# Attention scores as bf16 products of three-part splits, and part of the head sum moved from VectorE to TensorE

**Profile.** The page is one execution under the profiler, slowest core; times in us unless marked ns, Lnnn a source line. Parts: engine busy times, 40 slices in busy tenths (PEclk is TensorE's granted clock), DMA queues, the critical chain, the costliest instruction groups (busy, mean ns, idle before and its releaser), DMA issues. The chain is left out here.

```text
span 2195.5 us, 40718 instructions
## 1 busy us (share of the span) xinstructions
PE 1960.6 (89%) x9638; PEld 1252.9 (57%) x9638; DVE 1723.4 (78%) x4069; ACT 1633.7 (74%) x5239; POOL 1266.2 (58%) x2137
## 2 busy tenths in 40 slices
PE   4999999999989999999999587758996899999996
PEld 2455555555555555555555455325663577777775
DVE  4799999899999999999998333446886677777774
ACT  3688888888888888888887223249992688888884
POOL 2466767676767666767776433226884554444440
PEclk9799999999999999999999698768998999999999
DMA  1000000000000000000000311011222000000000
GB/s 46 1 1 4 1 20 4 3 12 9 4 3 19 2 5 12 9 4 1 16 4 1 119 58 57 6 31 62 102 96 94 1 1 1 1 1 1 1 1 20
DMA packets 30509, 45.93 MB, mean 21 GB/s; under 512 B 9352, under 2 KB 21904, under 8 KB 29952
## 3 DMA queue, kind: packets, MB, share of 16 engines
q1 hardware_dynamic: 29008, 40.52, 5.9%
q0 software_dynamic: 1248, 2.59, 0.4%
HBM read 39.34 MB, written 5.32 MB: 20 GB/s over the span
## 5 line engine op out<-in xcount | busy, mean ns | idle before, releaser
L405 ACT ACTIVATE a_prob<-a_scores,a_negmax 128x256 f32<-128x256 f32 x1536 | 704.8, 477 | 129.2 <-DVE a_negmax L506 105.9
L506 DVE TENSOR_REDUCE a_negmax<-a_scores 128x2 f32<-128x512 f32 x768 | 521.0, 679 | 70.5 <-PE a_scores L628 54.9
L628 PE MATMUL a_scores<-a_km,a_qT 32*128 32x512 f32 x1536 | 440.3, 652 | 17.0 <-issue 8.5
L639 PE MATMUL a_heads<-a_prob,a_diag 128*128 128x256 f32 x1536 | 402.5, 396 | 43.8 <-DVE a_acc L514 41.7
L639 PEld LDWEIGHTS a_heads<-a_prob,a_diag 128*128 128x128 f32 x1536 | 277.3, 193 | 191.8 <-issue 97.3
L308 POOL TENSOR_TENSOR a_diag<-ident,a_rowinv 128x256 f32<-128x256 f32 x384 | 244.2, 636 | 180.4 <-DVE a_rowinv L547 172.7
L405 ACT ACTIVATION_READ_ACCUMULATOR a_prob<-a_scores,a_negmax 128x1 f32 x1536 | 321.6, 209 | 0.0
L628 PEld LDWEIGHTS a_scores<-a_km,a_qT 32*128 32x128 f32 x1536 | 116.9, 186 | 143.4 <-issue 110.3
L1374 DVE TENSOR_TENSOR_SCAN c_state<-c_decay,c_psD 128x1024 f32<-128x1024 f32 x64 | 146.1, 2285 | 34.4 <-PE c_psD L1477 23.1
L1238 POOL TENSOR_TENSOR c_du<-c_state,c_c_row 128x1024 f32<-128x1024 f32 x64 | 151.3, 2365 | 33.7 <-DVE c_state L1374 24.3
L1819 ACT ACTIVATE d_prob<-d_psS,d_bias,d_inv 128x128 f32<-128x128 f32 (+1 forms) x256 | 122.2, 487 | 27.4 <-DVE d_bias L1953 26.9
(11 more groups left out here) (286 smaller groups left out, 4202.8 us busy)
## 6 DMA issues: line engine op xcount, KB each, us to landing
c_c_row<-c_rows SPq DMA_DIRECT2D x32, 512.0 KB, 3.7
a_w<-in_a_w SPq DMA_DIRECT2D x12, 256.0 KB, 2.6
b_w<-in_b_w SPq DMA_DIRECT2D x1, 2816.0 KB, 15.0
a_rows<-in_a_rows SPq DMA_DIRECT2D x12, 128.0 KB, 2.0
b_w<-in_b_w SPq DMA_DIRECT2D x1, 1536.0 KB, 18.1
d_wqkv<-in_d_wqkv SPq DMA_DIRECT2D x2, 768.0 KB, 6.1
b_rows_in<-in_b_blank SPq DMA_DIRECT2D x1, 1518.0 KB, 9.3
b_packed<-b_rows_in SPq DMA_DIRECT2D x5, 264.0 KB, 4.0
```

The lines of the kernel that those rows point to most:

```text
L405: ins = a.activation(prob[part % RING][:, c, :], psS[part % 2][:, c, :], ACT.Exp, bias=negmax[part % 2][:, c:c + 1], accum_out=rowsum[part ...
L506: v.tensor_reduce(negmax[part % 2][:, hs], psS[part % 2][:, hs, :], AX.X, ALU.max, negate=True).then_inc(s["negmax_ready"], 1)
L628: p.matmul(psS[part % 2][:, h * BH:(h + 1) * BH, :], qT[u][rows, t * P:(t + 1) * P], km[u][rows, c:c + BH, :], start=True, stop=True)\
L639: ins = p.matmul(psH[:, t, :], diag[part % RING][:, h, :], prob[part % RING][:, h * BH + 1, :], start=(j == 0 and h == 0), stop=(j == HG - ...
```

**Timings so far.**

| | before |
|---|---|
| median of 3 runs, us | 2186.76 (2186.22 to 2193.4) |
| profiled execution, us | 2197.54, span 2195.5 |
| mean granted TensorE clock | 0.954 |
| TensorE busy, whole span | 1960.6 us, 89% |
| VectorE busy | 1723.4 us, 78% |
| ScalarE busy | 1633.7 us, 74% |
| GpSimd busy | 1266.2 us, 58% |

**Reference program.**

```python
def layer(h, p):
    ...
    q = (h @ wq.T + bq_).reshape(bh, sl, H, DH)
    k = (h @ wk.T + bk_).reshape(bh, sl, H, DH)
    scores = jnp.einsum('blhd,bmhd->bhlm', q, k) * inv_sqrt_d
    w_avg = jax.nn.softmax(scores, axis=-1).mean(axis=1)
    new_w = jax.nn.softmax(CSCALE * w_avg + rel[None], axis=-1)
    sa = jnp.einsum('blm,bme->ble', new_w, h)
    h1 = _ln(h + sa, l1w, l1b)
    h2 = _ln(h1, l2w, l2b)
    ff = jax.nn.relu(h2 @ w1.T + b1_) @ w2.T + b2_
    return (_ln(h2 + ff, l3w, l3b), None)
```

**Patch.** The projections of queries and keys are made as a sum of three bf16 parts: ScalarE writes the first part, VectorE the remainder (two operations from PSUM), the second part and the third. SyncE writes the parts to a scratch tensor in HBM and reads them back spread, so that 72 rows (nine pairs of parts by eight dimensions) of one head lie on the partitions; this is placed 10 to 13 slots ahead. Each head's scores are then one bf16 product over 72 rows, and a pair of heads waits only for the exponentials of its own half of the PSUM buffer. The masking of keys by GpSimd goes. In every second slot (1 and 3 of four) TensorE sums three of the four heads and VectorE one; in the others each sums two, as before. The later work of a sequence gets other slots, VectorE takes a join ahead of the maxima, and ScalarE's queue issues the weight loads of later layers.

```diff
+ALONE = (1, 3)
+ADDS = QSLOTS - TPS * len(ALONE)
+PARTS = 3
+KROWS = PARTS * PARTS * DH
+SPREAD = 16 + PARTS * 16 + 16
...
             at = l * LSLOTS + q * QSLOTS
             if q == 0:
-                place(at - 9, "per_layer", l, q, 0)
-            place(at - 6, "project", l, q, 0)
-            place(at - 6, "mask", l, q, 0)
+                place(at - 14, "per_layer", l, q, 0)
+            place(at - 13, "project", l, q, 0)
+            place(at - 12, "split", l, q, 0)
+            place(at - 10, "spread", l, q, 0)
...
@@ -96,13 +100,17 @@
                 place(at + k + (4 if k % HG == 0 else 3), "head_sum", l, q, k)
             for t in range(TPS):
                 place(at + 4 * t + 7, "join", l, q, t)
-            for slot, kind, part in ((13, "mix", 0), (15, "turn_mix", 0), (16, "attend", 0), (16, "stats", 0),
-                                     (16, "rstd", 0), (17, "norm", 0), (18, "affine", 0), (19, "stats", 1),
-                                     (20, "rstd", 1), (22, "norm", 1), (22, "affine", 1), (26, "turn_n2", 0),
-                                     (27, "hidden", 0), (27, "hidden", 1), (31, "mlp", 0), (31, "stats", 2),
-                                     (31, "rstd", 2), (34, "norm", 2), (37, "affine", 2), (38, "turn_n3", 0)):
+            for slot, kind, part in ((11, "mix", 0), (13, "turn_mix", 0), (15, "attend", 0), (15, "stats", 0), (15, "rstd", 0), (16, "norm", 0), (17, "affine", 0), (18, "stats", 1), (19, "rstd", 1), (21, "norm", 1), (21, "affine", 1), (23, "turn_n2", 0), (24, "hidden", 0), (25, "hidden", 1), (27, "mlp", 0), (27, "stats", 2), (29, "rstd", 2), (35, "norm", 2), (36, "affine", 2), (38, "turn_n3", 0)):
                 place(at + slot, kind, l, q, part)
+            if q == SEQS - 1 and l + 1 < LAYERS:
+                for part, slot in enumerate((-10, 20, 25, 29, 32, 38)):
+                    place(at + slot, "load", l, q, part)
     return slots
+
+
+def summed(j):
+
+    return range(1, CH) if j in ALONE else range(1, CH, BH)
 
...
+        rest = sb("rest", [P, 2, L])
+        parts3 = ctx.enter_context(nc.sbuf_tensor("a_parts3", [P, 2, PARTS, L], BF16))
+
+        spread = [[ctx.enter_context(nc.sbuf_tensor(f"a_spread{u}_{k}", [KROWS, HEADS, L], BF16)) for k in range(2)]
+                  for u in range(2)]
+        scratch = nc.dram_tensor("a_split", (2, PARTS, P, L), BF16, kind="Internal").ap()
+        keys = scratch[1].rearrange("a (e h) t -> (a e) (h t)", h=HEADS).unsqueeze(0)\
+            .broadcast_to([PARTS, PARTS * DH, HEADS * L])
+
+        def queries(a):
+            return scratch[0, a].rearrange("(e h) t -> e (h t)", h=HEADS).unsqueeze(0)\
+                .broadcast_to([PARTS, DH, HEADS * L])
...
+                sp.sem_inc(s["spread_in"], SPREAD)
+                for group in groups:
+                    load(sp, 0, *group)
...
+                def do(kind, lay, steady, q, part):
+                    m = lay * SEQS + q
+                    u = q % 2
+                    if kind == "spread":
+                        sp.wait_ge(s["split_step"], (m + 1) * 6)
+
+                        sp.wait_ge(s["spread_in"], m * SPREAD + SPREAD)
+                        sp.dma_start(scratch.rearrange("k a p t -> p (k a) t"),
+                                     parts3[:].rearrange("p k a t -> p (k a) t")).then_inc(s["spread_in"], 16)
+                        sp.wait_ge(s["spread_in"], m * SPREAD + 16 + SPREAD)
+
+                        sp.wait_ge(s["scores_ready"], ((m - 2) * G8 + G8 + 2 * G8) * HALVES)
+                        sp.dma_start(spread[u][1][:], keys).then_inc(s["spread_in"], 16)
+                        for a in range(PARTS):
+                            sp.dma_start(spread[u][0][a * PARTS * DH:(a + 1) * PARTS * DH], queries(a))\
+                                .then_inc(s["spread_in"], 16)
+
+                run(sp, do)
...
                 def do(kind, lay, steady, q, part):
                     m = lay * SEQS + q
                     u = q % 2
                     if kind == "per_layer":
                         g.wait_ge(s["qk_in"], (lay + 1) * 48)
-                        g.tensor_tensor(bqs[:], qk_cols[:, 0:1], qscale[:], ALU.mult).then_inc(s["bqs_ready"], 1)
-                    elif kind == "mask":
-                        g.wait_ge(s["qk_ready"], m * 2 + 2)
-
-                        g.wait_ge(s["scores_ready"], ((m - 2) * G8 + G8 + 2 * G8) * HALVES)
-                        g.tensor_tensor(km[u][:], kT[:].unsqueeze(1).broadcast_to([P, CH, L]),
-                                        head_mask[:].unsqueeze(2).broadcast_to([P, CH, L]), ALU.mult)\
-                            .then_inc(s["km_ready"], 1)
+
+                        g.wait_ge(s["split_step"], lay * SEQS * 6)
+                        g.tensor_tensor(wqs[:], wq[:], qscale[:].broadcast_to([P, P]), ALU.mult)\
+                            .then_inc(s["wqs_ready"], 1)
+                        g.tensor_tensor(cols[:, 0:1], qk_cols[:, 0:1], qscale[:], ALU.mult).then_inc(s["wqs_ready"], 1)
+                        g.tensor_tensor(cols[:, 1:2], qk_cols[:, 1:2], one[:], ALU.mult).then_inc(s["wqs_ready"], 1)
...
                         g.wait_ge(s["head_done"], n - RING + 1 + RING)
-                        g.tensor_tensor(diag[part % RING][:], ident[:].unsqueeze(1).broadcast_to([P, BH, P]),
-                                        rowinv[part % RING][:, 1::BH].unsqueeze(2).broadcast_to([P, BH, P]),
-                                        ALU.mult).then_inc(s["diag_ready"], 1)
+                        heads = summed(part % HG)
+                        g.tensor_tensor(diag[part % RING][:], ident[:].unsqueeze(1).broadcast_to([P, len(heads), P]),
+                                        rowinv[part % RING][:, heads.start:heads.stop:heads.step].unsqueeze(2)
+                                        .broadcast_to([P, len(heads), P]), ALU.mult).then_inc(s["diag_ready"], 1)
...
-                run(g, do, first=("diag",), last=("mask",))
+                run(g, do, first=("diag",))
...
                     if kind == "project":
-                        a.wait_ge(s["bqs_ready"], lay + 1)
-
-                        a.wait_ge(s["scores_ready"], ((m - 2) * G8 + G8 + 2 * G8) * HALVES)
-                        a.activation(qT[u][:], src[:, 0, :], ACT.Identity, bias=bqs[:], scale=float(DH) ** -0.5)\
-                            .then_inc(s["qk_ready"], 1)
-
-                        a.wait_ge(s["km_ready"], m)
-                        a.activation(kT[:], src[:, 1, :], ACT.Identity, bias=qk_cols[:, 1:2])\
-                            .then_inc(s["qk_ready"], 1)
-
-                        a.wait_ge(s["qk_ready"], 2 * m + 2)
-                        a.sem_inc(t_free[b], 1)
+                        a.wait_ge(s["wqs_ready"], (lay + 1) * 3)
+
+                        a.wait_ge(s["spread_in"], (m - 1) * SPREAD + 16 + SPREAD)
+                        for k in range(2):
+                            a.activation(parts3[:, k, 0, :], src[:, k, :], ACT.Identity, bias=cols[:, k:k + 1])\
+                                .then_inc(s["split_step"], 1)
+                    elif kind == "load":
+                        n = (lay + 1) * SEQS
+                        if part == 0:
+                            a.wait_ge(s["wqs_ready"], (lay + 1) * 3)
+                            a.wait_ge(s["split_step"], n * 6 - 5)
+                        elif part == 1:
+                            a.wait_ge(s["n1_ready"], n)
+                        elif part == 2:
+                            a.wait_ge(s["h2_ready"], n)
+                        elif part == 3:
+                            a.wait_ge(s["act_ready"], n * FC)
+                        elif part == 4:
+                            a.wait_ge(s["y_ready"], n)
+                        else:
+                            a.wait_ge(s["hT_ready"], n + SEQS)
+                            a.wait_ge(s["h_tok_ready"], n + SEQS)
+                        load(a, lay + 1, *groups[part])
...
                 def sum_a(m, u, part):
 
                     n = m * G8 + part
                     t, j = part // HG, part % HG
+                    done = s["sum_done"] if j in ALONE else s["acc_step"]
+                    dst = acc[u] if j in ALONE and j == HG - 1 else psA
                     pr, inv = prob[part % RING], rowinv[part % RING]
                     v.wait_ge(s["recip_done"], n + 1)
 
@@ -481,17 +519,16 @@
 
                         v.wait_ge(s["mix_ready"], (m - 2) * TPS + TPS + 2 * TPS)
                         v.scalar_tensor_tensor(psA[:, t, :], pr[:, 0, :], inv[:, 0:1], rel[:, t, :],
-                                               ALU.mult, ALU.add).then_inc(s["acc_step"], 1)
+                                               ALU.mult, ALU.add).then_inc(done, 1)
                     else:
-                        v.scalar_tensor_tensor(psA[:, t, :], pr[:, 0, :], inv[:, 0:1], psA[:, t, :],
-                                               ALU.mult, ALU.add).then_inc(s["acc_step"], 1)
```

(99 more changed lines are left out.)

**Estimate beforehand.** The prediction took VectorE as the limit, with TensorE nearly as full before the change and given slack by it. Its terms summed as 2187 - 81 (steady slots) + 7 (first spread, weight loads) = 2113 us, range 2065 to 2165 eight times in ten.

**Effect.** Run time went down by 1.7%.

| | before | after |
|---|---|---|
| median of 4 runs, us | 2190.08 (2186.22 to 2195.27) | 2152.63 (2151.36 to 2153.12) |
| ratio | 1 | 0.9832, 95% interval 0.9806 to 0.9859 |
| profiled execution: span, us | 2195.5 | 2151.3 |

The change makes the kernel 1.7% faster, 37 us, half of the 74 us that were forecast. The profiled execution of before is one of its longer ones, so the two traces differ by 44 us.

A forecast was written before the change was run, and what follows sets the result against it.

The forecast's parts named there:

- The steady part: Steady part of the first stage: a slot of 2.83 us instead of 3.04, 384 x -0.21 = -81 us.
- TensorE was expected at 2.56 us a slot: TensorE in the first stage: lighter scores less a larger head sum, net about -0.34 us a slot, from 2.90 to 2.56.
- the four score products: Scores on TensorE: four bf16 products of 256 columns take 0.55 us a slot instead of 1.15.
- the head sum: Head sum on TensorE: half a head more a slot, at 0.52 us a head, adds 0.26 us.
- VectorE was expected at 2.75: VectorE in the first stage: level by count, -0.17 us a slot without the mask, so 2.86 falls to about 2.75.
- the split: Splitting projections into bf16 parts: VectorE's added operations cost 1.9 to 2.9 us a sequence, +0.24 to +0.36 a slot.
- The norm's wait: Third norm on VectorE, waiting while GpSimd masks keys: without the mask 1.4 us less a sequence, -0.17 a slot.
- the first spread through HBM and the weight loads on ScalarE's queue give back some 7: First trip of the parts through HBM, and issuing weight loads from ScalarE's queue: together lose some 7 us of the gain.
- The rival: Split's two SBUF operations stall behind GpSimd, 2 us more a sequence; VectorE rises to 3.2 us a slot: 2250 us; slower 0.12.

**Why the prediction was right in direction and twice too large.**

**The main cause of the measured outcome.** The gain comes from the two halves of the change together; in the kernel's time neither half brings it alone. Before, TensorE held the pace of stage a: it was busy 23.07 of the 24.01 us of a steady sequence. Moving the extra head to TensorE with the old f32 scores made the kernel slower, 2240.9 us (ratio 1.0212), with TensorE at 99%. The bf16 scores without that move (but with the new slots, the moved norm and without the masking, which no run separates from them) left the time where it was, 2193.7 us (1.0025), with VectorE at 97%: a steady sequence got shorter, 23.40 us, and the start and the weight loads told below took that back. Both together take 2152.6 us (0.9832): the bf16 scores cut the scores' TensorE time from 440.3 to 269.6 us, and the room is used to take four additions a sequence off VectorE, worth 41 us at the end. A steady sequence falls from 24.01 to 22.45 us.

**The steady part: right in total, partly by luck.** The prediction put a slot at 2.83 us instead of 3.04, -81 us over 384 slots. Measured in undisturbed sequences it is 2.81 instead of 3.00, -75 us. (The 3.04 was an average with disturbed sequences in it; in the two traces that average over the stage goes from 3.04 to 2.87.) TensorE was expected at 2.56 us a slot and takes 2.51, though its terms were off: the four score products take 0.70 us a slot instead of 0.55, and the head sum grew by 0.21 instead of 0.26, so the two make -0.23 where -0.34 was forecast. The engine's total still fell by 0.37, since records of different products overlap more: in the undisturbed sequences the busy times of its lines add up to 3.12 us a slot before and 2.87 after, the engine's own to 2.88 and 2.51. VectorE was expected at 2.75 and takes 2.68, since the split costs 2.0 us a sequence (expected 1.9 to 2.9) and the third norm's operations went from 1160 ns on average to 346.

**The norm's wait.** The prediction counted 1.4 us less of VectorE a sequence once the third norm no longer waits for GpSimd. In the kernel before with the norm alone moved one slot later, VectorE was rid of 1.6 us, but the sequence became only 0.25 us shorter (2172.0 us, 0.9927, some 14 us off the kernel), as TensorE was then busy 97% of it. Busy time taken from an engine counts only as far as the next engine allows.

**The step that failed: "the first spread through HBM and the weight loads on ScalarE's queue give back some 7".** This term stood on no row. The first spread cost 20.5 us and the loads 14, together five times as much:

- The start. The first score begins at 52.09 us instead of 31.57, +20.5 us. Writing the parts takes under 3 us; the 1152 KB that come back take 17.5 us from the first issue to the first score, at about 81 GB/s, with 0.19 of the DMA engines busy, three of sixteen, which is the leading size of the broadcast reads. With the reads of the first layer cut into pieces of 24 and 8 rows the kernel took 2138.6 us, 14 us less than the changed kernel. Of these, 4.7 us are the earlier first score (47.39 us); the others come from the next sequences, which had waited for spreads of their own (the first three took 18.1, 19.9 and 20.4 us instead of 24.5, 20.8 and 22.1, and TensorE's waits for spreads up to 120 us fell from 31.5 us to 17.2). The first score still comes 15.8 us later than before: 2.8 us from the issue of the write to that of the reads, and 12.9 from there to the first score.
- The weight loads. The sequence in which ScalarE issues the first three loads lasts 2.4 to 3.4 us longer than in a kernel with all weight loads on SyncE's queue, in five layers: 14 us. That is read from the sequences of one run; no run shows it in the end time alone, as with the loads on SyncE's queue they landed late behind the spread's reads and the kernel took 2223.4 us.

With these the sum is -75 + 20.5 + 14 = -40 us; the medians say -37. In the two traces stage a ends 48 us earlier. Some 6 of the 8 us between lie in the trace of before, whose execution took 2197.5 us where the median was 2190.1: its first four sequences last 102.3 us, four undisturbed ones 96.0, and in 17 us of them (69 to 86 us) TensorE is busy throughout at a granted clock of 0.50.

That the sum comes so near is partly luck, as it leaves out terms that nearly cancel. The three sequences at which the loop over the layers starts its next pass last 27.0 to 27.6 us before and 27.1 to 27.3 after, in all 4.5 us more above the undisturbed length; the four in which the second weights of the network are loaded last 23.1 to 25.1 us after, 5.5 us more in all; and the other sequences, in the first and the last layer above all, are about 8 us shorter in all than the undisturbed length. The same terms give the kernel with bf16 scores and the old head sum: its sequence of 23.40 us is worth -29, and the +34.5 of start and loads make +5 us, where 1.0025 (+5) is measured; a rough check only, as the granted clock was 0.93 in the sequences that were read.

**The rival.** The forecast's way to a slower kernel, 2250 us, was that the split's two operations on SBUF would stall behind GpSimd. They did not: in none of the 48 sequences did the cast take more than 0.43 us or the subtraction more than 0.69.

**What to carry to other kernels.**

Where two engines are both near 95%, as here, moving work from one to the other paid only once the receiver had been made lighter: read both busy times in one undisturbed period, and charge each change to the engine that holds the pace after it. Price a new way through HBM by its first uses, where nothing hides it, and look at the leading size of a broadcast read, since it can leave the transfer to a few DMA engines. A queue with large transfers in it isn't the place for small loads that someone waits for, and a load issued from a computing engine costs that engine its issue.

**What the runs showed of the hardware.**

- A short stop of ScalarE was followed by a slower TensorE: in 6 us around 1.92 us without exponentials TensorE was busy for 3.60 us; its granted clock was then 0.53 over 3.5 us, though it was busy all of them, and 1.00 in the 3.5 us behind. Such a sequence was 2.4 to 3.4 us longer than in the kernel that issues the loads from SyncE's queue.
- Reading 1152 KB on more DMA engines did not shorten it in proportion: the share rose from 0.19 to 0.48, and the rate only from 81 to 96 GB/s over the 13 us windows of the two kernels. What holds the rate there was not tried.
- The same operation of VectorE, the third norm on 128 elements a partition from SBUF, took 1243 ns on average in the four sequences read before, where GpSimd masks keys beside it, and 340 in four sequences of the same kernel with the norm alone moved one slot later. In one timeline of before, two such operations end at 702.06 us, 0.08 us behind GpSimd's masking. The Trainium skill (SBUF — State Buffer, section "SBUF: two separate sides") states that the two share a port pair that, for some of VectorE's operations, one of them holds for a whole instruction; the trace agrees.
